# Splitting the weight units of an image tower with two DMA transfers and a negation

## The chip, the cores and the metric

The kernel runs on the 8 cores of one Trainium2 chip; each core works on one of 8 batch items, and no core exchanges data with another. The metric is the device time of the slowest core, in microseconds (us). A core has a matmul engine (TensorE, PE in the profile, with its weight loads as PEld), VectorE (DVE), ScalarE (ACT), GpSimd (POOL) and SyncE (SP), each with its own instruction queue, and 16 DMA engines that move data between memory and the core's SBUF. A DMA is issued from the queue of one of these engines and counts 16 on its semaphore when all of it has landed.

## The reference, cut to what matters

For each batch item: a state-space token mixer (exponentials, sines and a small sum for 256 channels and 512 steps), a class token put in front (257 tokens of 512), then attention and a product-key mixture, all in float32:

```python
qkv = einsum('bsh,hf->bsf', layernorm(h), w_qkv)          # 512 -> 3 x 16 heads x 128
scores = einsum('bhqd,bhkd->bhqk', q, k) / sqrt(128); probs = softmax(scores)
h = h + einsum('bsf,fh->bsh', einsum('bhqk,bhkd->bhqd', probs, v), w_o)
q = layernorm(h) @ Wq                                      # 4 heads x 2 halves x 64
final_scores, experts = top 8 of (top 8 of q1 . keys1) + (top 8 of q2 . keys2)
hidden = silu(einsum(x, e_down[experts])) * relu(final_scores)
out = h + einsum(hidden, e_up[experts])
```

The weights are the same for all cores. They are read in 50 units of [128, 1024] float32 (512 KB): units 0 to 15 hold the query and key weights of a head, 16 to 31 the value and output weights of a head (U_VO = 16), 32 and 33 Wq (U_WQ = 32), 34 to 49 e_up (U_UP = 34, LATE = 48). e_down comes in 32 further blocks of 256 KB ("down rows").

## The kernel before, in words

Products that must be exact to float32 are made of three matmuls on the fast type float32r (fp32r in the profile): a weight is split into a high part, its value rounded to fp32r, and a low part, the rest; so are the tokens (x_high, x_low), and `split_product` (L94) multiplies high by high, high by low and low by high. Unsplit float32 matmuls are used for units 0 and 1 (L880) and for units 34 to 47 (L1123).

`WeightStream` splits the units 2 to 33 and 48, 49. In the kernel before, a unit is loaded once by SP into one of four raw buffers (w_raw, L161), ScalarE rounds it into a high slot (`high`, L173) and VectorE subtracts the high part from the raw one into a low slot (`low`, L178). There are six slots of a high and a low part each, 8 KB per partition together. `load` may only overwrite a raw buffer when `low` of the unit four before is done. A slot is free again when the matmuls of its unit are done (`used`). Down rows are split in the same way (`DownRing`: L207, L213, L217).

The order on every engine is written out by hand. There are five stages. (1) The mixer: VectorE makes arguments, from 10.7 us on ScalarE computes exponentials and sines, the other engines of the core wait for these. (2) First layer norm, and the unsplit products of units 0 and 1. (3) The loop over 16 heads for queries, keys and scores ("the head loop" here): PE runs `project` on both halves of unit i, then `scores(i - 1)`; ScalarE copies the keys of head i (t_kh, L759), runs `high` for one or two units ahead (`split_at`), then the exponentials of head i - 1 (t_exp, L735), then the queries of head i + 1; VectorE runs `low` behind the query part. (4) The values and outputs ("the output loop"): PE runs `values(0)` to `values(4)`, `spread(0)`, `spread(1)` (L914, L915), `values(5)`, and then for each head h `output(h)`, `spread(h + 2)`, and from h = 3 on `values(h + 3)`. ScalarE runs `value_high` (t_vh, L748), a down row's `high` at odd h, `value` (t_v, L742) and `high` of unit 22 + h; VectorE runs `scale_values` (t_v_scaled, L816), `value_low` (t_vl, L820), `low` of unit 22 + h (L178) and at odd h a down row's `low` (L217). `output(h)` needs t_vl of h; t_vl needs t_vh, t_vh needs t_v_scaled, t_v_scaled needs `spread(h)` and, on VectorE's queue, everything ahead of it. (5) Second layer norm, Wq (units 32, 33), and the experts: 32 steps of down products, gates and up products, in which ScalarE and VectorE make the gates (e_v) and VectorE the weights (e_w, L1381 and L1382) that PE waits for.

GpSimd issues no DMA in the kernel before. It sets constants, waits for the mixer's end (`grown`), clears buffers (L684 to L690, L1410), and in stage 5 clears e_class_q (L1414), for which VectorE waits, and does four operations on e_chosen and d_low (L1417, L1420, L217).

## Time and profile before

| what | value |
|---|---|
| time, median of 3 runs | 377.88 us (375.45 to 377.96) |
| span of the profiled execution, slowest core (core 3) | 376.5 us (the only time given for it) |
| spans of the 8 cores | 370.9 to 376.5 us |
| PE busy | 297.1 us (79%) |
| DVE busy | 279.4 us (74%) |
| ACT busy | 234.6 us (62%) |
| POOL busy | 11.9 us (3%) |
| DMA traffic | 36.25 MB, 30.2% of 16 engines' span on SP's queue |

A busy share is a mean over stages with different limits; what ended an engine's wait is read in the timeline of the stage. In a timeline row stand the start in us, the duration in us, the engine, the source line, the operation with its output and inputs, the count and, in brackets, the engine's idle time before it and what released it. Matmuls overlap: a row of 0.28 us for one matmul goes with a pitch of about 0.12 us.

### The profile page before, as it was taken

To read this page: it belongs to the slowest core of one execution; us is meant where nothing else is said; L and a number is where in the kernel's file an instruction comes from. 1 tells how busy PE (TensorE), PEld (TensorE's weight loads), DVE (VectorE), ACT (ScalarE), POOL (GpSimd) and SP (SyncE) were. 2 spreads that over 40 slices of the span, in tenths; PEclk is the share of its full clock that TensorE was granted. 3 is DMA by queue.
4 is the path that set the end of the run, shared out by engine and by line. 5 is a ranking of instruction groups with operands and counts; after the bars stand their busy time and mean duration, and the time that the engine had idled before them with its cause. 6 is when DMAs were issued, how large, how long until landed. Compare 5 with 4: busy or idle time off the path is not lost.

```text
span 376.5 us, 7765 instructions; the slowest of 8 cores (370.9 to 376.5 us)
## 1 busy us (share of the span) xinstructions
PE 297.1 (79%) x2464; PEld 267.6 (71%) x2464; DVE 279.4 (74%) x589; ACT 234.6 (62%) x599; POOL 11.9 (3%) x19
## 2 busy tenths in 40 slices
PE   0122404697899999999789898899879999999975
PEld 0111304596788888877778897899869999998865
DVE  3999899566566766671566566778999988878973
ACT  0799995353576665562444543479867978769610
POOL 0000000400000000000000000000510000000000
PEclk9999999999699999999879999999999999999999
DMA  7100000008545353441155544000023455313302
GB/s 190 73 1 0 0 0 4 3 2 221 200 148 189 108 193 123 138 152 74 57 161 203 171 165 143 27 1 2 1 57 86 140 182 181 112 57 111 114 3 56
DMA packets 13255, 36.25 MB, mean 96 GB/s; under 512 B 1440, under 2 KB 2592, under 8 KB 13216
## 3 DMA queue, kind: packets, MB, share of 16 engines
q1 hardware_dynamic: 13216, 35.76, 30.2%
q8 instruction: 21, 0.34, 0.4%
q14 instruction: 18, 0.15, 0.2%
HBM read 35.23 MB, written 0.53 MB: 95 GB/s over the span
## 4 chain that ended last, share of the span: by engine, by line
PE 56%; ACT 15%; DVE 14%; issue 10%; DMA 3%; DVEq 0%; ACTq 0%; SPq 0%
PE psum L94 32%; PE psum L1123 9%; PE psum L901 4%; ACT m_z L483 4%; ACT m_angle L473 3%; DVE e_v L1295 3%; PE psum L1142 3%; PE psum L880 2%; DVE e_v L1300 2%; DMA w_raw<-weights 2%; PE psum L525 2%; ACT e_v L1203 2%; PE psum L562 2%; ACT w_high L173 2%; DMA m_inputs<-mix 1%
## 5 line engine op out<-in xcount | busy, mean ns | idle before, releaser
L1203 ACT ACTIVATE e_v<-e_second,e_first 128x128 f32<-128x128 f32 x224 | 68.6, 393 | 0.0
L1295 DVE SCALAR_TENSOR_TENSOR e_v<-e_v,e_tau 128x512 f32<-128x512 f32 x64 | 48.8, 781 | 8.9 <-ACT e_v L1203 8.3
L1123 PE MATMUL psum<-e_w,w_raw 128*128 128x258 f32 x224 | 53.4, 381 | 0.0
L94 PE MATMUL psum<-x_high,w_high 128*128 128x258 f32 x176 | 52.2, 297 | 0.0
L94 PE MATMUL psum<-x_low,w_high 128*128 128x258 f32 x176 | 50.4, 286 | 0.0
L94 PE MATMUL psum<-x_high,w_low 128*128 128x258 f32 x176 | 50.3, 286 | 0.0
L178 DVE TENSOR_TENSOR w_low<-w_raw,w_high 128x1024 fp32r<-128x1024 f32 x34 | 41.5, 1225 | 11.2 <-ACT w_high L173 11.2
L1123 PEld LDWEIGHTS psum<-e_w,w_raw 128*128 128x128 f32 x224 | 40.4, 190 | 4.6
L173 ACT CAST w_high<-w_raw 128x1024 fp32r<-128x1024 f32 x34 | 35.4, 1047 | 8.2 <-DMA w_raw<-weights 7.3
L94 PE MATMUL psum<-x_high,d_high 128*128 128x258 f32 x128 | 39.8, 311 | 0.0
L94 PEld LDWEIGHTS psum<-x_high,w_high 128*128 128x128 f32 x176 | 33.8, 192 | 7.2 <-issue 6.8
L94 PE MATMUL psum<-x_high,d_low 128*128 128x258 f32 x128 | 36.4, 284 | 0.0
L94 PE MATMUL psum<-x_low,d_high 128*128 128x258 f32 x128 | 36.3, 283 | 0.0
L94 PEld LDWEIGHTS psum<-x_low,w_high 128*128 128x128 f32 x176 | 34.0, 193 | 0.0
L94 PEld LDWEIGHTS psum<-x_high,w_low 128*128 128x128 f32 x176 | 33.9, 192 | 0.0
L514 PE MATMUL psum<-constants,m_uh 128*128 128x128 f32 x32 | 7.8, 424 | 24.6 <-DVE m_uh L405 13.4
L94 PE MATMUL psum<-t_vh,w_high 128*128 128x258 f32 x64 | 19.7, 309 | 7.8 <-DVE t_vl L820 7.8
L514 PEld LDWEIGHTS psum<-constants,m_uh 128*128 128x128 f32 x32 | 6.3, 223 | 26.1 <-issue 26.1
L94 PEld LDWEIGHTS psum<-x_high,d_high 128*128 128x128 f32 x128 | 24.3, 190 | 0.5
L1142 PE MATMUL psum<-constants,e_v 128*128 128x128 f32 x128 | 19.1, 273 | 7.0 <-DVE e_w L1382 4.6
L94 PEld LDWEIGHTS psum<-x_low,d_high 128*128 128x128 f32 x128 | 24.3, 190 | 0.5
L94 PEld LDWEIGHTS psum<-x_high,d_low 128*128 128x128 f32 x128 | 24.2, 189 | 0.0
(230 smaller groups left out, 687.6 us busy)
## 6 DMA issues: line engine op xcount, KB each, us to landing
w_raw<-weights SPq DMA_DIRECT2D x50, 512.0 KB, 3.5
d_raw<-down_rows SPq DMA_DIRECT2D x32, 256.0 KB, 3.6
out<-tokens SPq DMA_DIRECT2D x4, 129.0 KB, 2.9
m_inputs<-mix SPq DMA_DIRECT2D x1, 259.0 KB, 3.5
e_keys<-keys SPq DMA_DIRECT2D x2, 128.0 KB, 4.6
constants<-consts SPq DMA_DIRECT2D x1, 96.5 KB, 3.3
```

What stands on the lines that cost most here:

```text
L94: last = pe.matmul(out, w, v, start=start and n == 1, stop=stop and n == 3 * len(terms))
L173: act.copy(self.H[self.nth(u)[1]][:, :], self.RAW[:, u % self.RAWS]).then_inc(self.highs, 1)
L178: pool.tensor_tensor(self.L[slot][:, :], self.RAW[:, u % self.RAWS], self.H[slot][:, :].bitcast(F32), ALU.subtract).then_inc(self.lows, 1)
L473: last = act.activation(self.A[:, :, b], PS[:, 0, 0:NCH], ACT.Identity, bias=core.QUARTER, scale=float(b))
L483: last = act.activation(self.Z[:, :, b], PS[:, 0, NCH:2 * NCH], ACT.Exp, scale=float(b))
L514: last = pe.transpose(PS[:, self.TURN_BANKS[n % 4], a * P:(a + 1) * P], self.UH[:, g, a0 + a].rearrange("p n r -> p (n r)"), core.IDENT)
L525: last = pe.matmul(self.core.PS[32 * i:32 * i + 32, h // (NCH // 2), c:c + BLOCKS], self.Z[:, h], self.U[:, h], start=True, stop=True)
L901: last = pe.matmul(PS[0:HEADS, self.CP, 0:T], self.RW[:, t, h], self.E[:, h % 3, t, 0:T], start=h == 0 and t == 0, stop=h == HEADS - 1 and ...
L1123: last = pe.matmul(o, stream.raw(u, part, f), self.WF[:, c % self.WS], start=start, stop=stop)
L1142: last = pe.matmul(PS[:, self.G + c % 2, y * P:(y + 1) * P], self.V[:, (TT * rg + y) % self.VS, n, r], core.IDENT, start=n == 0, stop=n == ...
L1203: made = act.activation(self.V[:, i % self.VS, h, r], self.S2[:, y * KH + h], ACT.Identity, bias=self.S1[:, y * KH + h, rg * self.RG + r:r ...
L1295: dve.scalar_tensor_tensor(a, a, self.TAU[:, y * KH + h:y * KH + h + 1], a, ALU.is_ge, ALU.mult).then_inc(self.kept, 1)
```

## The change

The split of a unit takes another way. GpSimd's DMA queue reads the unit from memory into the high slot with a float32 to fp32r conversion on the way (`round_in`), ScalarE writes the negated high part into the low slot (`negative`), and a second transfer of GpSimd's queue reads the same unit from memory again and adds it to the low slot (`add_in`). So raw minus high stands in the low slot, and VectorE takes no part. The raw buffers serve only units 0, 1 and 34 to 47. The slots are eight instead of six, each with semaphores of its own; the scratch space of the software DMA rings is cut to 8192 bytes to make room for them.

The negations of units 2, 3 and 4 stand at the very head of ScalarE's queue, ahead of the mixer's exponentials; `negative(5 + i)` stands in head i of the head loop, and `negative(21 + h)` in head h of the output loop, where `high(22 + h)` stood. GpSimd's queue holds two roundings ahead: `add_in(u)`, then `round_in(u + 2)`.

```diff
-    RAWS, SLOTS = 4, 6
+    RAWS, SLOTS = 4, 8
     EARLY = 3
-    READY = 4
     WHOLE = 2
+    AHEAD = 2
...
+    def round_in(self, pool, u):
+        if u >= LATE:
+            pool.wait_ge(self.used, U_UP)
+        elif u - self.WHOLE >= self.SLOTS:
+            pool.wait_ge(self.used, u - self.SLOTS + 1)
+        pool.dma_start(self.H[self.slot(u)][:, :], self.source[u]).then_inc(self.highs[self.slot(u)], 16)
+
+    def negative(self, act, u):
+        n = self.slot(u)
+        act.wait_ge(self.highs[n], 16 * self.turn(u))
+        act.activation(self.L[n][:, :], self.H[n][:, :].bitcast(F32), ACT.Copy, scale=-1.0).then_inc(self.negated, 1)
+
+    def add_in(self, pool, u):
+        n = self.slot(u)
+        pool.wait_ge(self.negated, self.nth(u) + 1)
+        pool.dma_start(self.L[n][:, :], self.source[u], accum_op=ALU.add).then_inc(self.lows[n], 16)
+
+    def bring_early(self, pool):
+        units = range(self.WHOLE, self.WHOLE + self.EARLY)
+        for u in units:
+            self.round_in(pool, u)
+        for u in units:
+            self.add_in(pool, u)
+
+    def bring(self, pool):
+        first = self.WHOLE + self.EARLY
+        for u in range(first, first + self.AHEAD):
+            self.round_in(pool, u)
+        for u in range(first, U_UP):
+            self.add_in(pool, u)
+            if u + self.AHEAD < U_UP:
+                self.round_in(pool, u + self.AHEAD)
+
+    def wait_split(self, pe, u):
+        pe.wait_ge(self.lows[self.slot(u)], 16 * self.turn(u))
...
         as_g = lambda ap: wide(ap.rearrange("p (g n) -> p g n", g=2)[:, :, :, None], [P, 2, NST, 2])
+        for u in range(stream.WHOLE, stream.WHOLE + stream.EARLY):
+            stream.negative(act, u)
         act.wait_ge(self.args, 2)
...
             act.activation(a, a, ACT.Sin, scale=-TWO_PI).then_inc(self.rotations, 1)
-        stream.high(act, stream.WHOLE)
...
             act.copy(self.KH[:, i % 2], PS[:, self.K[i % 2], 0:TP]).then_inc(self.kh, 1)
-            for u in self.split_at(i):
-                stream.high(act, u)
+            stream.negative(act, stream.WHOLE + stream.EARLY + i)
...
-            if HEADS + stream.SLOTS + h < U_UP:
-                stream.high(act, HEADS + stream.SLOTS + h)
+            if HEADS + stream.WHOLE + stream.EARLY + h < U_UP:
+                stream.negative(act, HEADS + stream.WHOLE + stream.EARLY + h)
...
-            for u in self.split_at(i):
-                self.stream.low(dve, u)
...
-            if HEADS + self.stream.SLOTS + h < U_UP:
-                self.stream.low(dve, HEADS + self.stream.SLOTS + h)
...
         def values(i):
-            pe.wait_ge(stream.lows, stream.nth(U_VO + i)[0] + 1)
+            stream.wait_split(pe, U_VO + i)
...
             if c % 2 == 0 and LATE <= self.next_late(c) < UNITS:
-                stream.high(act, self.next_late(c))
+                stream.negative(act, self.next_late(c))
...
-            if c % 2 and LATE <= self.next_late(c - 1) < UNITS:
-                self.stream.low(dve, self.next_late(c - 1))
...
-    nc = bass.Bass("TRN2", target_bir_lowering=False)
+    nc = bass.Bass("TRN2", target_bir_lowering=False, dynamic_dma_scratch_size=8192)
...
             @block.gpsimd
             def _(pool):
                 mixer.gpsimd(pool)
+                stream.bring_early(pool)
                 pool.wait_ge(mixer.grown, 2)
                 attention.gpsimd_set(pool)
                 experts.gpsimd_set(pool)
+                stream.bring(pool)
+                for u in range(LATE, UNITS):
+                    stream.round_in(pool, u)
                 experts.gpsimd(pool)
+                for u in range(LATE, UNITS):
+                    stream.add_in(pool, u)
...
-                for u in range(stream.WHOLE + 1, stream.READY):
-                    stream.high(act, u)
...
-                for u in range(stream.WHOLE, stream.READY):
-                    stream.low(dve, u)
```

What this moves, at the three places that the prediction speaks of. At the very head of ScalarE's queue, before:

```order
L459 COPY m_round<-m_dr 128x256
L460 ACTIVATE m_tanh<-m_dr 128x128
L461 ACTIVATE m_e<-m_dr 128x128
L463 COPY m_round<-m_ang 128x256
L465 ACTIVATE m_er<-m_dr 128x128 x4
```

and now (L187 is `negative`, L491 the copy that was L459):

```order
L187 ACTIVATE w_low<-w_high 128x1024 x3
L491 COPY m_round<-m_dr 128x256
L492 ACTIVATE m_tanh<-m_dr 128x128
L493 ACTIVATE m_e<-m_dr 128x128
L495 COPY m_round<-m_ang 128x256
```

Three operations, each of which waits for a transfer, now stand ahead of everything that ScalarE does in the mixer.

On ScalarE where the output loop begins, before (the two L748 are `value_high(0)` and `value_high(1)`, then `value(4)`, and L173 is `high` of unit 22; unit 21 had its `high` in head 15 of the head loop):

```order
L213 CAST d_high<-d_raw 128x512
L748 CAST t_vh<-t_v_scaled 128x258 x2
L742 COPY t_v<-psum 128x258
L173 CAST w_high<-w_raw 128x1024
L748 CAST t_vh<-t_v_scaled 128x258
```

and now, where L187 is the negation of unit 21:

```order
L243 CAST d_high<-d_raw 128x512
L774 CAST t_vh<-t_v_scaled 128x258 x2
L768 COPY t_v<-psum 128x258
L187 ACTIVATE w_low<-w_high 128x1024
L774 CAST t_vh<-t_v_scaled 128x258
```

The rows read alike, but the unit is another: `values(5)`, which PE runs ahead of `output(0)`, takes unit 21, and it now waits for the transfer behind this negation.

On GpSimd at the end of the stream and the begin of the experts, before:

```order
L1410 MEMSET e_keys 128x1024
L1414 MEMSET e_class_q 128x512
L1417 TENSOR_TENSOR e_chosen<-e_chosen,e_pairs 128x512
L1420 TENSOR_TENSOR e_chosen<-e_chosen,e_beyond 128x512
L217 TENSOR_TENSOR d_low<-d_raw,d_high 128x512 x2
```

and now (L182 is `round_in`, L192 `add_in`; 60 of the 68 transfers stand ahead of these rows on the queue):

```order
L192 DMA w_low<-weights 128x1024 x2
L182 DMA w_high<-weights 128x1024 x2
L1433 MEMSET e_class_q 128x512
L1436 TENSOR_TENSOR e_chosen<-e_chosen,e_pairs 128x512
L1439 TENSOR_TENSOR e_chosen<-e_chosen,e_beyond 128x512
L247 TENSOR_TENSOR d_low<-d_raw,d_high 128x512 x2
L192 DMA w_low<-weights 128x1024 x2
```

The memset of e_class_q now stands behind the roundings of units 48 and 49, and these wait until the products of units 32 and 33 are done.

## Rows read from the trace of the kernel before

**Rows 1.** The page: span, busy time by engine, the two splitting operations.

```profile
span 376.5 us, 7765 instructions; the slowest of 8 cores (370.9 to 376.5 us)
PE 297.1 (79%) x2464; PEld 267.6 (71%) x2464; DVE 279.4 (74%) x589; ACT 234.6 (62%) x599; POOL 11.9 (3%) x19
...
L178 DVE TENSOR_TENSOR w_low<-w_raw,w_high 128x1024 fp32r<-128x1024 f32 x34 | 41.5, 1225 | 11.2 <-ACT w_high L173 11.2
L173 ACT CAST w_high<-w_raw 128x1024 fp32r<-128x1024 f32 x34 | 35.4, 1047 | 8.2 <-DMA w_raw<-weights 7.3
```

**Rows 2.** The chain of waits: start us, us, what ended last there.

```profile
87.61 6.06 DMA w_raw<-weights
...
106.75 4.15 PE psum L94 x33
110.90 0.97 PE psum L901 x4
```

**Rows 3.** The page's DMA queue, and landing times of w_raw (its tile view).

```profile
q1 hardware_dynamic: 13216, 35.76, 30.2%
...
DMA to landing us min/median/max: 3.2/3.5/9.3
```

**Rows 4.** Stretches: busy us by engine, granted clock, DMA share, GB/s.

```profile
5.00:10.00 5.00, 0.00 (x0) 0.00 (x0) 3.62 (x14) 0.00 (x0) 0.00 (x0) 1.00 1.01 247
...
178.50:233.00 54.50, 46.69 (x356) 45.16 (x355) 32.85 (x55) 25.73 (x48) 0.00 (x0) 0.94 0.46 151
```

**Rows 5.** Timeline of the start: SyncE's loads, ScalarE's first work.

```profile
1.97 1.84 SPq L161 DMA_DIRECT2D w_raw<-weights  x4
...
11.98 0.40 ACT L459 COPY m_round<-m_dr 128x256 f32<-128x256 f32 x1
...
17.38 1.06 ACT L478 ACTIVATE m_sin<-m_ang 128x1024 f32<-128x1024 f32 x1 [0.60 <-DVE m_ang L357]
```

**Rows 6.** Timeline of the first heads: GpSimd, ScalarE, PE.

```profile
74.67 0.95 POOL L1410 MEMSET e_keys<- 128x1024 f32 x1
...
93.75 1.04 ACT L173 CAST w_high<-w_raw 128x1024 fp32r<-128x1024 f32 x1 [1.70 <-DMA w_raw<-weights]
...
95.40 0.55 PE L94 MATMUL psum<-t_kh,t_qh 128*128 128x258 f32 x1 [3.47 <-ACT t_exp L735]
```

**Rows 7.** Cores; then lines L880 and L901 on core 2: ns, first and last start.

```profile
core 2: 376.3 us, clock 0.982
...
L880 PE MATMUL psum<-n_centred,w_raw x32: 378/380/529, 79.0 to 85.9; 128*128 128x258 f32 x32
...
L901 PE MATMUL psum<-t_exp,t_row_inverse x64: 377/381/391, 97.5 to 171.2; 128*16 128x257 f32 x64
```

**Rows 8.** Timeline where the output loop begins: PE, ScalarE, PE again.

```profile
178.49 0.29 PE L94 MATMUL psum<-x_high,w_high 128*128 128x258 f32 x1
...
181.87 1.05 ACT L173 CAST w_high<-w_raw 128x1024 fp32r<-128x1024 f32 x1 [0.80 <-PE psum L94]
...
186.60 0.42 PE L94 MATMUL psum<-t_vh,w_low 128*128 128x258 f32 x1
```

**Rows 9.** Timeline of a period of the output loop, and its last L173.

```profile
204.27 0.41 ACT L748 CAST t_vh<-t_v_scaled 128x258 fp32r<-128x258 f32 x1 [2.14 <-DVE t_v_scaled L816]
...
205.73 1.23 DVE L178 TENSOR_TENSOR w_low<-w_raw,w_high 128x1024 fp32r<-128x1024 f32 x1 [0.52 <-ACT w_high L173]
206.87 0.42 DVE L816 TENSOR_TENSOR t_v_scaled<-t_v,psum 128x258 f32<-128x258 f32 x1
...
223.16 1.04 ACT L173 CAST w_high<-w_raw 128x1024 fp32r<-128x1024 f32 x1
```

**Rows 10.** Timeline of the experts: VectorE's first MAX8, its last L178s, PE.

```profile
246.88 0.29 DVE L1264 MAX8 e_top<-e_first 128x8 f32<-128x128 f32 x1 [0.63 <-ACT e_second L1218]
...
359.40 1.23 DVE L178 TENSOR_TENSOR w_low<-w_raw,w_high 128x1024 fp32r<-128x1024 f32 x1
...
361.18 0.63 PE L1142 MATMUL psum<-constants,e_v 128*128 128x128 f32 x4 [2.03 <-DVE e_w L1382]
```

76 lines of the change are left out of this document (33 added, 43 removed).

## The prediction

> **What bounds the kernel now.** I read the page first, then the chain of waits, then the timeline of each stage that the change touches. The page shows that the operation taken off VectorE is worth 34 times 1.225 us = 41.5 us of its 279.4, while ScalarE's half, 34 times 1.047 us, is replaced by another pass of the same size [rows 1]. That is a sum of work, not of time: the chain shows which of it matters. In the head loop a period is 4.15 + 0.97 = 5.12 us long, all of it PE [rows 2], so VectorE's 1.2 us per head is worth nothing there. Three places are left. First, at the loop's start the chain is 6.06 us of "DMA w_raw" [rows 2]: ScalarE waits (1.70 us for one unit) for loads that could only start once the raw buffers were free, and PE stands 3.47 us [rows 6]. Second, the output loop: there the reader is to see one closed circle [rows 9]. ScalarE copies t_vh at 204.27 and then rounds a unit, VectorE subtracts it at 205.73, and only then scales the next value at 206.87, for which ScalarE's next t_vh waits. A head takes 3.75 us: from the first rounding of a unit there, at 181.87 [rows 8], to the last, at 223.16 [rows 9], it is eleven heads in 41.3 us. PE is busy 46.69 of 54.5 us in this stage [rows 4]. Third, the tail, where PE waits 2.03 us for e_w behind a subtraction of 1.23 [rows 10]. Against these three stands what is now queued behind a transfer.
>
> **The change part by part**, against the profiled span of 376.5 us. It lies 1.4 under the median of the runs (377.88) and 1.0 above the lowest (375.45), so I add 1 at the end.
>
> *The start, +3.5.* Before, ScalarE starts its copy at 11.98, and the exponentials and sines that follow are the chain for the next 35 us; the only slack is 0.60 [rows 5]. Now three negations stand ahead, each behind a rounding transfer. SP has issued its four raw loads of 512 KB by 3.8 us [rows 5], 2.46 MB with the two small ones, and between 5 and 10 us the 16 engines are full at 247 GB/s [rows 4]. GpSimd adds 3 times 0.524 = 1.57 MB. If the two queues share evenly from 3 us on, its bytes move at 124 GB/s and the third unit lands at 15.7; if GpSimd had all of it, at 9.4. I take 15, near the even share. The negation (1.05, as L173 [rows 1]) ends at 16.1, against 11.98 + 0.60: 3.5 us late, and nothing later on ScalarE gives it back. Bounds: 0 (landed by 11.4) and 8 (a converting transfer at half the even share for its last unit). The 1.28 us table load that now lies under the wait is inside this count.
>
> *The first heads, -4.6.* Units 2 to 4 are split long before 80 us, and the roundings of 5 and 6 are issued behind GpSimd's memsets, which end at 75.6 [rows 6], some 11 us ahead of their negations. ScalarE's waits go, and with them the slow clock of PE after its idle time: the first matmul there takes 0.55 us. Without a stall, after L880's first start come 7.2 us of L880, 9 + 24 + 9 + 12 matmuls at a pitch of 0.12 (6.5 us) and 0.4 of gaps, so L901 starts 14.1 us after L880. On core 2 it is 97.5 - 79.0 = 18.5 [rows 7], which is 4.4 too many. Core 2 ends at 376.3 [rows 7]; with as much off, it ends at 371.9, 4.6 below 376.5, and I let it stand for the slowest core. Bounds: -2 (a unit is still late) and -6.1 (all of the chain's DMA piece [rows 2]).
>
> *The head loop, 0.* GpSimd issues two transfers per 5.12 us and has two heads between the negation of u and that of u + 2, which waits for the rounding issued behind the first. Covered by PE's 5.12 us; if the cover went, each us of lateness over it would come sixteen times.
>
> *The output loop, +9.9.* This is where a wait takes the place of VectorE's work. `values(5)` takes unit 21. PE starts it at 178.49 [rows 8], with unit 21 split in head 15, and ends `output(0)`, 24 matmuls later, at 181.6. Now the negation of unit 21 stands behind `value(4)`. ScalarE is through with that at 181.87 - 0.80 = 181.07 [rows 8], so the negation ends at 182.1, then GpSimd issues the adding transfer, then it lands. Call this last step L. Nothing in the trace shows an adding transfer. The nearest rows are the plain loads: 3.5 us median, 9.3 in the crowd of the start [rows 3]; these are the two ends. A unit takes 30.2% of 376.5 us over 35.76 MB, times 0.524 MB = 1.67 us of the 16 engines [rows 3]. I take L = 6: 3.5, plus 1.67 for the part that it must also fetch, plus 0.8 for GpSimd's issue (twice SP's). PE then starts `values(5)` at 188.1 instead of 178.49. After far shorter idle times it runs matmuls of 0.42 instead of 0.28 us [rows 8], so the 24 matmuls until `output(0)` ends take 5.2 us (24 x 0.215) instead of 3.1: that end comes at 193.3. From there the circle through VectorE is open: t_vh no longer waits for a subtraction. ScalarE's next negation (unit 22) ends 3.3 us after `output(0)`, lands L later, and `values(6)` starts at 193.3 + 3.3 + 6 = 202.6. Then nine more value heads. PE alone would need 26 matmuls = 3.15 us each, so 0.6 less than now. But the transfers per head are one rounding, one adding and half a down row: 1.67 + 1.67 + 0.42 = 3.76 us of the 16 engines, if the adding one costs no more than a load. I take 3.7. After the last `values(15)` starts, 7 us are left (12 matmuls, then `output(13)` to `output(15)` with their latencies). End: 202.6 + 33.3 + 7.0 = 242.9, before 233.0 [rows 4]: +9.9. With L = 3.5 and 3.15 us per head the end is 232.8: 0. With L = 9.3 and 3.9 per head (3.3 + 9.3 us over three heads is 4.2) it is some 19 later.
>
> *The experts, -1.2.* e_class_q is cleared only after two issues of GpSimd that wait for the last Wq product; VectorE's first MAX8 (246.88 [rows 10]) then comes 1.5 us later, but VectorE idles 2 us in the next ten, waiting for ScalarE: 0 (bounds 0 and +1.5). At the tail the subtraction at 359.40 goes, and e_w and PE behind it come 1.2 us sooner; the second one is covered by PE. Units 48 and 49 have 5 us to spare.
>
> Sum: 376.5 + 3.5 - 4.6 + 9.9 - 1.2 = 384.1; with the 1 for the runs, **385**.
>
> One rule is weighed here. The row says that a plain load of a unit costs 1.67 us of the engines [rows 3], and the sum takes the same for the adding one. The Trainium skill, "Collectives: The Full Stack", section on the bandwidth ceiling, says that a reduction inside the DMA engines is slower than a copy because it needs two source reads on the same ring, measured at about half the copy's rate. No run here shows it yet; it is the second rival. The Trainium skill, "DMA: Bandwidth & Descriptors", section on the anatomy of a DMA, fits a transfer from GpSimd's queue as 2.0 us plus bytes over 436 GB/s, which is an estimate of 3.2 us for a unit; with it instead of 6 the output loop would come out even.
>
> **The rivals.**
> (a) *Quick transfers, faster.* L stays near a plain load's 3.5 to 4 us and the early units land by 11.4 us. For it: the engines are only 46% busy in the output loop [rows 4]. Then the start costs 0 to 1, the output loop 0 to +1, and 376.5 + 0.5 - 4.6 + 0.5 - 1.2 = 371.7, with the 1 added 372.7. It decides if L is under 4.2.
> (b) *The adding transfer occupies the engines twice.* A head then takes 1.67 + 3.34 + 0.42 = 5.4 us of them, more than PE's 3.15 and than the 3.75 of now: the queue becomes the bound of the output loop. Ten adding and eight rounding transfers with their down rows, 10 x 3.34 + 8 x 1.67 + 4 = 51 us from 197 on, bring `values(15)` to 248 and the end to 255, +22: 397. Against it: the head loop would need 5.4 of 5.12 us too, and I don't count that.
> (c) *A balance.* The first heads' gain of 4.6 and the tail's 1.2 pay a start of 1.5 and an output loop of +4 (L = 4.6): 376.5 - 0.3, with the 1 some 377. For it: all four terms are near their smaller halves.
> (d) *The split is not taken off at all*: excluded by the order of instructions, which has no subtraction of a unit on VectorE.
>
> **How the numbers follow.** Forecast (379 to 391): 0.45. (a) 0.20. (b) 0.17. (c) 0.18. The range must leave out at most 2 in 10: from 372, where (a) lies, to 397, where (b) lies, with about half of the 0.20 and half of the 0.17 outside. What a measurement of this kernel can tell from no change is about 1%, 3.8 us. Under 374.1: 0.20 from (a) and little else, 0.21. Between 374.1 and 381.7: (c) and the lower edge of the forecast, 0.23. Above: 0.56.
>
> **What would show it.** On ScalarE's row, its first negation's wait and the start of the copy that was at 11.98: 16 if right, 12 in (a). PE's first L901 14 us after L880. A PE idle time of about 10 us ahead of `values(5)`, released by the adding transfer; its landing time is L. The period of t_vh in the output loop: 3.7, with 3.15 in (a), 5.4 in (b), and the DMA share there near 1. VectorE's busy time near 238. PE's wait of 2.03 at 361 gone. The prediction is wrong above all if L isn't near 6, or if GpSimd needs longer than 1 us to issue a transfer: then the head loop is late too.

## The result and the profile after

The changed kernel takes 411.31 us (median of 5 runs, 408.4 to 426.96) against 377.88 (375.45 to 378.71): 1.088 times as long, 95% interval 1.082 to 1.094. Some executions of every kernel show a lower granted clock on the cores of one or both dies and take longer (426.96 us is one); ratios and intervals are of the others. The forecast was 385, its range 372 to 397. The direction was right; the loss is 33.4 us where some 7 were forecast.

The page of the slowest core, number 1: the span, its busy row of VectorE, PE, its clock and the DMA engines in 40 slices of 10.2 us, the two load queues, and the chain's shares.

```profile
span 407.6 us, 7730 instructions; the slowest of 8 cores (400.5 to 407.6 us)
PE 303.7 (75%) x2464; PEld 273.4 (67%) x2464; DVE 240.6 (59%) x555; ACT 233.0 (57%) x599; POOL 60.3 (15%) x87
PE   0013114699989999990948677789987999999986
PEclk9999999999999999996778988899999999999999
DMA  7940000077998998974099979723001264613151
...
q0 software_dynamic: 9792, 35.66, 38.1%
q1 hardware_dynamic: 8320, 17.94, 14.1%
...
PE 31%; DMA 28%; ACT 19%; DVE 10%; issue 9%; POOL 2%; DVEq 0%; ACTq 0%; POOLq 0%
```

VectorE is busy for 240.6 us, as foreseen ("near 238"). The digits show the rest (slices counted from 0): from slice 10 to 16, in the head loop, the DMA engines are at 8 and 9, from 20 to 25, in the output loop, at 7 to 9; PE has holes at slices 18 and 20, and from 18 to 25 its clock is at 6 to 9 tenths. Queue 0 carries the 68 transfers of GpSimd: 38.1% of 407.6 us is 155.3 us, 2.28 us of the 16 engines for each, against 1.67 for a load of the same size before [rows 3].

How long they take to land, and who waits (groups and issues of the same page; a row of issues ends with the median time from issue to landing):

```profile
L187 ACT ACTIVATE w_low<-w_high 128x1024 fp32r<-128x1024 f32 x34 | 35.9, 1058 | 73.1 <-DMA w_high<-weights 73.1
L94 PE MATMUL psum<-x_high,w_high 128*128 128x258 f32 x176 | 54.7, 311 | 27.9 <-DMA w_low<-weights 27.5
...
w_high<-weights POOLq DMA_DIRECT2D x34, 512.0 KB, 8.5
w_low<-weights POOLq DMA_DIRECT2D x34, 512.0 KB, 7.2
```

ScalarE's negations wait 73.1 us for rounding transfers, and PE waits 27.5 us for adding ones. Before, ScalarE's roundings had waited 7.3 us for loads in all, and VectorE's subtractions 11.2 us for ScalarE [rows 1].

Where the time went, stage by stage. The borders are first starts on PE: the first raw product (L880 before, L901 after), the first and the last column sum, `values(5)`, and the first mean of the second norm. Slowest core against slowest core (3 before, 1 after), and in brackets the difference of the means over all eight cores. In the kernel before two stages vary from core to core: the first heads take 16.9 to 19.9 us, the experts 143.3 to 147.2.

| stage | forecast | before | after | difference |
|---|---|---|---|---|
| start, to the first raw product | +3.5 | 80.3 | 86.1 | +5.9 (+5.8) |
| first heads, to the first column sum | -4.6 | 19.9 | 13.8 | -6.2 (-4.4) |
| head loop, to the last column sum | 0 | 73.5 | 78.2 | +4.7 (+4.2) |
| to `values(5)` | part of +9.9 | 4.8 | 15.7 | +10.9 (+10.4) |
| output loop, to the second mean | part of +9.9 | 54.4 | 71.7 | +17.3 (+16.0) |
| experts | -1.2 | 143.7 | 142.2 | -1.5 (-1.6) |

The sum is 31.1, the difference of the two spans. The chain of waits has it in a few pieces (start, length, what):

```profile
2.85 15.10 DMA w_high<-weights
...
93.51 6.76 DMA w_high<-weights
102.51 9.50 DMA w_high<-weights
114.25 9.14 DMA w_high<-weights
125.63 8.73 DMA w_high<-weights
136.96 8.53 DMA w_high<-weights
...
187.41 6.12 DMA w_low<-weights
...
204.88 11.38 DMA w_high<-weights
218.50 7.48 DMA w_high<-weights
228.22 8.96 DMA w_high<-weights
239.97 8.39 DMA w_high<-weights
250.05 7.05 DMA w_low<-weights
```

The pieces in the head loop tell the mechanism: a rounding transfer is issued, lands 8 to 9 us later, is negated, GpSimd issues the adding transfer of that unit and behind it the rounding of the unit two further on, which is the next piece of the chain. From 114.25 to 125.63 to 136.96 it is 11.4 and 11.3 us for two heads, 5.7 each, where PE needs 5.12 [rows 2]. I call this circle of issue, landing, negation and next issue the ring.

### The profile page after: what moved, and what is told of

It is laid out like the page before. It is cut to its first block, busy times and chain, and to the rows that moved or that the text cites. A ratio compares the mean times of both kernels' runs of the same rounds, so it can differ in the third digit from the quotient of the medians.

```text
span 407.6 us, 7730 instructions; the slowest of 8 cores (400.5 to 407.6 us)
## 1 busy us (share of the span) xinstructions
PE 303.7 (75%) x2464; PEld 273.4 (67%) x2464; DVE 240.6 (59%) x555; ACT 233.0 (57%) x599; POOL 60.3 (15%) x87
## 3 DMA queue, kind: packets, MB, share of 16 engines
q0 software_dynamic: 9792, 35.66, 38.1%
q1 hardware_dynamic: 8320, 17.94, 14.1%
## 4 chain that ended last, share of the span: by engine, by line
PE 31%; DMA 28%; ACT 19%; DVE 10%; issue 9%; POOL 2%; DVEq 0%; ACTq 0%; POOLq 0%
DMA w_high<-weights 25%; PE psum L94 16%; PE psum L1144 7%; ACT e_v L1224 4%; ACT m_angle L505 3%; ACT m_z L515 3%; DMA w_low<-weights 3%; ACT w_low L187 3%; DVE e_v L1316 3%; PE psum L1163 2%; DVE e_v L1321 2%; POOL w_low L192 2%; PE psum L556 1%; PE psum L922 1%; PE psum L593 1%
## 5 line engine op out<-in xcount | busy, mean ns | idle before, releaser
L187 ACT ACTIVATE w_low<-w_high 128x1024 fp32r<-128x1024 f32 x34 | 35.9, 1058 | 73.1 <-DMA w_high<-weights 73.1
L94 PE MATMUL psum<-x_high,w_high 128*128 128x258 f32 x176 | 54.7, 311 | 27.9 <-DMA w_low<-weights 27.5
L192 POOL DMA_DIRECT2D w_low<-weights x34 | 29.6, 871 | 234.6 <-ACT w_low L187 207.9
L1144 PE MATMUL psum<-e_w,w_raw 128*128 128x258 f32 x224 | 53.4, 381 | 0.0
L94 PE MATMUL psum<-x_high,w_low 128*128 128x258 f32 x176 | 52.1, 296 | 0.0
L94 PE MATMUL psum<-x_low,w_high 128*128 128x258 f32 x176 | 52.1, 296 | 0.0
L94 PEld LDWEIGHTS psum<-x_low,w_high 128*128 128x128 f32 x176 | 35.8, 203 | 0.0
L94 PEld LDWEIGHTS psum<-x_high,w_low 128*128 128x128 f32 x176 | 35.7, 203 | 0.0
L845 DVE TENSOR_TENSOR t_vl<-t_v_scaled,t_vh 128x258 fp32r<-128x258 f32 x16 | 6.8, 428 | 44.7 <-ACT t_vh L774 44.7
L823 DVE SCALAR_TENSOR_TENSOR t_ql<-psum,t_qh 128x258 fp32r<-128x258 f32 x16 | 6.8, 426 | 43.1 <-ACT t_qh L752 43.1
L182 POOL DMA_DIRECT2D w_high<-weights x34 | 27.0, 797 | 16.6 <-PE psum L94 16.3
```

Of the source, the lines that this page charges most:

```text
L94: last = pe.matmul(out, w, v, start=start and n == 1, stop=stop and n == 3 * len(terms))
L182: pool.dma_start(self.H[self.slot(u)][:, :], self.source[u]).then_inc(self.highs[self.slot(u)], 16)
L187: act.activation(self.L[n][:, :], self.H[n][:, :].bitcast(F32), ACT.Copy, scale=-1.0).then_inc(self.negated, 1)
L192: pool.dma_start(self.L[n][:, :], self.source[u], accum_op=ALU.add).then_inc(self.lows[n], 16)
L1144: last = pe.matmul(o, stream.raw(u, part, f), self.WF[:, c % self.WS], start=start, stop=stop)
```

## Experiments

**The head of ScalarE, the transfers' kind, the ring.** Four kernels. In every execution of them the granted clock of all cores is near 0.9 over the span, and 0.81 in the head loop (late negations, and roundings three ahead), so that the head loop takes 82 us of PE and hides what it cost in the changed kernel. The kernel before, beside them, was granted as little in part of its executions only (median 387.04 us, but 380.86 in one with 0.97 to 0.99 on all cores). Ratios to it here mix two clocks and show little; the four are compared with one another, outside the head loop.

*Late negations.* ScalarE negates units 2 to 4 behind its last sine.

```diff
-        for u in range(stream.WHOLE, stream.WHOLE + stream.EARLY):
-            stream.negative(act, u)
         act.wait_ge(self.args, 2)
...
             act.activation(a, a, ACT.Sin, scale=-TWO_PI).then_inc(self.rotations, 1)
+        for u in range(stream.WHOLE, stream.WHOLE + stream.EARLY):
+            stream.negative(act, u)
```

> The changed kernel with one edit: ScalarE negates units 2 to 4 not ahead of the mixer's first copy but behind its last sine. Theory (the three waits at the head of ScalarE are the start's cost): the copy that started at 19.0 us goes back to about 12, PE's first raw product (L901, 86.1 us) comes 5.8 us earlier, near 80.3, and the time falls from 411.3 to about 405.5. Rival (a later split of units 2 to 4 is late for the first heads, or the shared memory traffic of the start is what costs): the first raw product stays near 86, or the stage between it and the first column sums grows from 13.8 us to 18 and more, and the time stays within 2 us of 411.

Measured: 413.27 us, ratio 1.079 (1.065 to 1.092). The copy is back at 11.56 us, but PE's first raw product starts at 81.3 (mean of the cores), against 84.2 in the changed kernel and 83.6 in the kernel with roundings three ahead (below), which has the old start and this clock: 2.3 to 2.9 us of the 5.8. PE's growth passes (runs of 128 small matmuls each at the end of the mixer) wait, in its timeline, for no engine, just while the three adding transfers run (their packets fill the queue from 61.5 to 70.8 us):

```profile
60.88 1.91 PE L556 MATMUL psum<-m_u,m_z 128*32 128x16 f32 x127 [0.74 <-issue]
67.47 1.91 PE L556 MATMUL psum<-m_u,m_z 128*32 128x16 f32 x128 [4.68 <-issue]
72.14 1.37 PE L556 MATMUL psum<-m_u,m_z 128*32 128x16 f32 x86 [2.76 <-issue]
```

Before, these waits are 1.3 to 2.2 us, the longest of them:

```profile
65.95 1.91 PE L525 MATMUL psum<-m_u,m_z 128*32 128x16 f32 x128 [2.21 <-issue]
```

The DMA queues tell what PE waits for. Queue 8, "instruction", brings a packet of 16 KB between the passes, over the same 16 engines. First this kernel's queues from 62.8 to 65 us, then from 65 to 66.1, then those of the kernel before from 63 to 65 (packets, MB, share of the 16 engines):

```profile
q0 software_dynamic: 127, 0.45, 104.8%
```

```profile
q0 software_dynamic: 50, 0.20, 98.5%
q8 instruction: 1, 0.02, 5.4%
```

```profile
q8 instruction: 1, 0.02, 2.8%
```

In the kernel before, the packet starts 0.25 us before the pass ends (63.49 against 63.74); here it starts at 65.08, 2.3 us after the pass has ended at 62.79, as the engines are full of the adding transfers. In both, PE goes on 1.4 to 1.6 us after the packet is over. So it is on all eight cores: in the wait ahead of this pass (at 67.47 and 65.95 us in the rows) the packet starts 2.1 to 3.6 us after PE's last matmul here and 0.2 to 0.8 us ahead of its end in the kernel before, and 1.3 to 1.6 us after the packet's end PE runs again.

*All plain, all rounding.* In the first, the same 68 transfers are plain copies (the edit shown); in the second only the adding ones are changed, to rounding ones. The products are wrong in both.

```diff
-        pool.dma_start(self.H[self.slot(u)][:, :], self.source[u])...
-        pool.dma_start(self.L[n][:, :], self.source[u], accum_op=ALU.add)...
+        pool.dma_start(self.H[self.slot(u)][:, :], self.source[u].bitcast(F32R))...
+        pool.dma_start(self.L[n][:, :], self.source[u].bitcast(F32R))...
```

> The changed kernel with the same 68 transfers in the same places on GpSimd's queue, but as plain copies of 512 KB: neither rounding nor accumulation (high and low parts are then both the weights themselves; the products are wrong). Theory (a transfer that converts or accumulates holds the 16 engines longer than a copy of the same bytes: 38.1% of 407.6 us over 68 transfers is 2.28 us each against 1.68 for one of SP's queue): the share of queue 0 falls to about 28% of the span (1.68 us each), landings fall from 8.5 and 7.2 us toward 4 to 5, the period of the adding issues in the head loop goes from 5.42 to the 5.1 of PE, and the time falls to 390 to 397, the start (about 6 us) and the late negation of unit 21 staying. Rival (the doubled traffic itself, 54 MB instead of 36, is the cause): 2.28 us each, and 409 to 413 us.

> The changed kernel with the adding transfers replaced by rounding ones of the same source and target (no accumulation; the low part is then the whole weight and the products are wrong). If the accumulation is what costs: queue 0 costs as little per transfer as plain copies do, and the time is that of the plain kernel, 390 to 397. If the rounding is what costs, or both alike: queue 0 stays near 2.3 us per transfer and the time near 411. By the changed kernel's landings (8.5 us median of the rounding, 7.2 of the adding transfer) I lean to the rounding: about 405 to 411.

Measured: ratio 1.054 (1.037 to 1.072) and 1.054 (1.037 to 1.070). Queue 0 and the landings, of the plain kernel first (span 402.1 us), then of the rounding one (401.2 us):

```profile
q0 software_dynamic: 9792, 35.66, 28.8%
...
w_high<-weights POOLq DMA_DIRECT2D x34, 512.0 KB, 6.3
w_low<-weights POOLq DMA_DIRECT2D x34, 512.0 KB, 5.0
```

```profile
q0 software_dynamic: 9792, 35.66, 30.7%
...
w_high<-weights POOLq DMA_DIRECT2D x34, 512.0 KB, 6.5
w_low<-weights POOLq DMA_DIRECT2D x34, 512.0 KB, 5.6
```

A plain copy costs 28.8% x 402.1 / 68 = 1.70 us of the 16 engines, a rounding one 30.7% x 401.2 / 68 = 1.81. I had leaned to the rounding as the dear one; it is the accumulation. The doubled traffic alone, rival of the first expectation, is not the whole cause: the bytes are the same in all three, and the output loop is 61 us in both (mean of the cores) instead of 71 in the late-negations kernel.

*Roundings three ahead.* `AHEAD = 2` becomes 3.

> The changed kernel with the rounding transfers issued three units ahead of their adding ones instead of two. Theory (the 16 engines are full: share 0.92 in the head loop, 0.87 in the output loop): earlier issues only queue up, landings of the rounding grow from 8.5 to some 12 us, and the time stays within 3 us of 411. Rival (a serial ring is the bound: negation, issue of the adding one, issue of the rounding one behind it, 8.5 us to landing, negation, once per two units): the waits of ScalarE for roundings (84 us in 27) mostly vanish, the head loop takes 74 us again instead of 78.8 and the output loop some 10 less, and the time falls to about 396 to 400.

Measured: ratio 1.057 (1.045 to 1.070). My theory fell: queue 0 is as full as in the changed kernel (38.6%), and the roundings land after 8.6 us as they did, not after 12, but ScalarE's waits for them go from 51.3 us (the late-negations kernel) to 3.2, and the output loop from 71.4 to 61.7 (means of the cores). The rival, the serial ring, holds.

**The ring and unit 21 at the full clock.** In the kernels from here on the granted clock is 0.95 and more over the span. First the changed kernel once more, as a measure.

> The changed kernel unaltered, as the measure for the three beside it (the granted clock in the head loop differs between chips: 1.0 in the changed kernel's first profile, 0.8 in the profiles of the four runs since). Both theories: 1.07 to 1.09 of the time before. If 0.8 is granted there here too, PE's head loop takes 82 us, which covers the late roundings (they took 78.2 us on a PE that needs 73.3), and the ratio is near 1.075.

Measured: 412.0 us, 1.088 (1.084 to 1.092). I had laid the 0.8 to the chip; but two later kernels on that same chip (adding transfers after the growth, one head later) were granted 0.98 and more on every core in their profiles, so it is not the chip alone.

*Unit 21 early.*

```diff
         probability(HEADS - 1)
         value(1)
+        stream.negative(act, HEADS + stream.WHOLE + stream.EARLY)
...
-            if HEADS + stream.WHOLE + stream.EARLY + h < U_UP:
-                stream.negative(act, HEADS + stream.WHOLE + stream.EARLY + h)
+            if HEADS + stream.WHOLE + stream.EARLY + h + 1 < U_UP:
+                stream.negative(act, HEADS + stream.WHOLE + stream.EARLY + h + 1)
```

> The changed kernel with one edit: ScalarE negates unit 21 behind value(1) instead of behind value(4), and each unit after it one place earlier too. Theory (the wait of PE ahead of values(5), 11.0 us on core 1 between the first spread and values(5), is the late negation plus one adding transfer of 7 to 8 us): that wait falls to 0 to 3 us, and the time by 8 to 10 us. Rival (the output loop is bound by the engines' share, so that what is not waited there is waited two heads later): the stage from values(5) to the last output grows by as much, and the time stays within 3 us.

Measured: 398.25 us, 1.052 (1.048 to 1.056), 13.75 us less. The wait ahead of `values(5)`, in PE's timeline, is the 10.38 us of the changed kernel (first row) and here 3.16 (second fence). The output loop did not grow, it fell to 64.5 us (mean 65.2, against 70.9); every later unit is negated, and so issued, a place earlier too.

```profile
193.77 0.55 PE L94 MATMUL psum<-x_high,w_high 128*128 128x258 f32 x1 [10.38 <-DMA w_low<-weights]
```

```profile
186.56 0.36 PE L94 MATMUL psum<-x_high,w_high 128*128 128x258 f32 x1 [3.16 <-DMA w_low<-weights]
```

*Both edits.*

> The changed kernel with both edits: roundings three units ahead, and unit 21 negated behind value(1). Theory of the serial ring: the output loop (values(5) to the second mean) took 61.2 us with the roundings three ahead, against 71.8 before; with the boundary gone as well the sum of both edits, some 17 to 20 us under the changed kernel. Theory of full engines (a rounding transfer 1.81 us of the 16 engines and an adding one 2.75, 4.98 us per head with the down rows against the 3.15 of PE in the output loop): the second edit brings at most 5 us more than the first one alone did, since the ten adding and eight rounding transfers behind values(5) need 46 us of the engines.

Measured: 384.54 us, 1.015 (1.011 to 1.020): 27.5 us less than the changed kernel, more than I expected of either theory. The head loop is what I had left out: here, at full clock, it takes 73.0 us instead of 77 to 81 on the cores. Output loop 58.8.

*GpSimd negates units 2 to 4.* Both edits, with these passes on GpSimd ahead of the adding transfers and off ScalarE.

```diff
+            n = self.slot(u)
+            pool.wait_ge(self.highs[n], 16 * self.turn(u))
+            pool.tensor_scalar(self.L[n][:, :], self.H[n][:, :].bitcast(F32), -1.0, None, ALU.mult).then_inc(self.negated, 1)
             self.add_in(pool, u)
```

> As the kernel with both edits, and units 2 to 4 are negated by GpSimd, not by ScalarE, so that nothing of the stream stands at the head of ScalarE and the adding transfers still run before 30 us. Moving the three negations behind ScalarE's last sine gave only 2.3 us of the 5.8 at PE's first raw product: PE's growth passes at 61 to 72 us then stood behind 'issue' 4.68 and 2.76 us instead of 2.21 and 1.94, while the adding transfers ran. Theory (those transfers delayed PE's instructions): the first raw product starts near 78.5, 5 us before that of the kernel with both edits, and the time falls by 5 us more, to about the time of the kernel before (ratio 0.99 to 1.02). Rival (the growth passes are late for another reason, or GpSimd's passes over 128x1024 slow VectorE's chain by as much): first raw product at 81 or later, 2 us or less.

Measured: 383.04 us, 1.011 (1.004 to 1.017); the first raw product at 82.3 (mean). The rival holds. GpSimd's timeline on core 6, then VectorE's:

```profile
13.72 3.12 POOL L201 TENSOR_SCALAR w_low<-w_high 128x1024 fp32r<-128x1024 f32 x1
17.38 0.90 POOL L192 DMA_DIRECT2D w_low<-weights  x1 [0.55 <-POOL w_low L201]
18.00 3.11 POOL L201 TENSOR_SCALAR w_low<-w_high 128x1024 fp32r<-128x1024 f32 x1
```

```profile
13.88 1.51 DVE L373 TENSOR_SCALAR m_t<-m_ang 128x512 f32<-128x512 f32 x1
...
17.90 3.50 DVE L385 TENSOR_SCALAR m_t<-m_ang 128x512 f32<-128x512 f32 x1
```

Before, these two VectorE operations take 0.42 and 0.37 us. The second now ends 0.29 us after GpSimd's pass (21.40 and 21.11 us); the first lies at the start of a pass and ends inside it. 3.50 us is the extreme, seen on two cores; on the others these operations take 0.71 to 1.61 us. Over the eight cores, 14 of the 16 end 0.27 to 0.29 us after a pass does. That this is what still makes the start late fits, but no run shows it by itself.

*Adding transfers after the growth.* Both edits; ScalarE negates late, as in the first experiment, and GpSimd issues the three adding transfers no longer in `bring_early` but only when the mixer has grown.

```diff
                 pool.wait_ge(mixer.grown, 2)
+                for u in range(stream.WHOLE, stream.WHOLE + stream.EARLY):
+                    stream.add_in(pool, u)
                 attention.gpsimd_set(pool)
```

> The changed kernel with the roundings three ahead and unit 21 negated behind value(1), and for units 2 to 4: negated by ScalarE behind its last sine, and their adding transfers issued only once the mixer has grown (some 72 us), ahead of GpSimd's memsets. With GpSimd's own negations (2.77 to 3.12 us each at 10 to 21 us) VectorE's m_ang came 3.1 to 5.3 us late for ScalarE's sine; with the adding transfers at 58 to 66 us PE's growth passes were late. If both readings hold, neither is left, PE's first raw product starts at about 78.5 (mean of the cores; 84.2 in the changed kernel, 82.3 with GpSimd's negations), and the ratio is 1.00 instead of 1.011. Rival (three more roundings in the first 10 us are themselves what makes the start late, through the loads of the mixer's inputs): first raw product at 81 or later, ratio 1.01.

Measured: 378.29 us, ratio 0.999 (0.996 to 1.002). The first raw product starts at 78.4 us (mean of the cores), the time before. The three roundings still run in the first 10 us, so that the expectation's rival is out. With all mended, the change is worth nothing: the first heads give 4.4 us (mean; 5.9 on the slowest cores), and the stage to `values(5)` (6.3 instead of 4.8, mean) and the output loop (58.2 instead of 54.3, mean) take them back.

**What the adding transfer costs.** The changed kernel without its 34 adding transfers (PE waits for the negation only).

```diff
         pool.wait_ge(self.negated, self.nth(u) + 1)
-        pool.dma_start(self.L[n][:, :], self.source[u], accum_op=ALU.add).then_inc(self.lows[n], 16)
...
-        pe.wait_ge(self.lows[self.slot(u)], 16 * self.turn(u))
+        pe.wait_ge(self.negated, self.nth(u) + 1)
```

> The changed kernel without its 34 adding transfers: PE waits for the negation only (the low part is then minus the high part, and the products are wrong). It tells the rounding transfer's own cost: by the kernel with 68 rounding transfers it is 1.81 us of the 16 engines, so queue 0 takes 34 x 1.81 = 61.5 us, about 16% of the span, landing in 4 to 5.5 us instead of 8.5. The adding one is then 155.3 - 61.5 = 93.8 us over 34 = 2.76 us. Time: the head loop goes back to 73 us from 78.2, the wait ahead of values(5) from 11 to about 3.5 us, the output loop to some 52 to 55 from 71.8: 407.6 - 5 - 7.5 - 18 = 377 for the span, 380 for the runs (ratio 1.005), the start's 5.8 us still in. Rival (the rounding is the dear one, 2.3 us or more): queue 0 at 78 us or more, and a ratio of 1.02 and more.

Measured: span 371.3 us, and 372.9 and 373.4 us in two executions, without an interval. The queue and the landing:

```profile
q0 software_dynamic: 4896, 17.83, 16.7%
...
w_high<-weights POOLq DMA_DIRECT2D x34, 512.0 KB, 4.4
```

16.7% x 371.3 / 34 = 1.82 us for a rounding transfer. The adding one is (155.3 - 62.0) / 34 = 2.74 us of the 16 engines, 1.6 times a plain copy. It is no effect of the crowd: the first three adding transfers of the late-negations kernel run with nothing beside them but single instruction packets, and take 53.4% of 16.0 us (57 to 73 us), 2.85 us each. The head loop takes 73.0 us with the ring still two long, since a rounding now lands in 4.4 us and not in 8.5. So the ring was long enough for quick transfers, and a longer one is enough for slow ones: the loss in the head loop was their product. The output loop takes 46.8 us here (mean), less than the 51.5 of the next kernel, which has a second transfer that only rounds: the second transfer costs time there whatever its kind.

*Rounding in place of adding, in the kernel with the adding transfers after the growth.* Its products are wrong too.

> The kernel whose adding transfers of units 2 to 4 come after the mixer's growth, roundings three ahead and unit 21 early (ratio 0.999), with every adding transfer replaced by a rounding one to the same place (the low part is then the whole weight; wrong products). Theory (engine time is what is left in the output loop: 2.76 + 1.81 + 0.42 = 4.99 us per head there, share of the engines 0.94, PE waits 11.3 us for adding transfers): with 1.81 for 2.76 a head needs 4.04 us, PE's waits fall to 4 us or less, the stage from values(5) to the second mean from 58.4 to 52 to 54, ratio about 0.985. Rival (the hand-overs bound it, or PE's clock after them): 57 to 58 us, ratio 0.995 to 1.0.

Measured: span 365.0 us, 366.63 us in that one execution, without an interval. From `values(5)` to the second mean it takes 51.8 us instead of 58.4, and PE's waits for the low halves, from the head loop's end on, are 3.6 instead of 11.3 us. Most of what is left in the output loop is engine time, not the hand-overs.

**VectorE's place in the output loop before.** *One head later:* the kernel before, splitting each unit one head later.

```diff
-            if HEADS + stream.SLOTS + h < U_UP:
-                stream.high(act, HEADS + stream.SLOTS + h)
+            if h and HEADS + stream.SLOTS + h - 1 < U_UP:
+                stream.high(act, HEADS + stream.SLOTS + h - 1)
...
-                self.stream.low(dve, HEADS + self.stream.SLOTS + h)
+                self.stream.low(dve, HEADS + self.stream.SLOTS + h - 1)
```

> The kernel before with one edit: in the output loop ScalarE and VectorE split the unit one head later, so that its slot has been free since the head before. The trace of before has, per head, end of output(h), then the rounding 1.04, then the subtraction 1.23, then t_v_scaled 0.42, t_vh 0.41, t_vl 0.43, then output(h + 2). Theory (what VectorE's subtraction cost there was its place behind the wait for the slot, not its 1.2 us): the loop goes from 3.75 to PE's 3.15 to 3.3 us per head, the stage from values(5) to the second mean from 54.4 to about 49, ratio 0.985 to 0.99. Rival (VectorE's and ScalarE's work per head, 2.4 and 2.2 us with their hand-overs, is itself the bound): 54 again, ratio 0.995 to 1.0.

Measured: 379.68 us, 1.004 (1.000 to 1.008). No gain (the stage takes 53.8 us instead of 54.3): the wait for the slot was not the circle. ScalarE still stands 1.5 to 2.1 us per head for VectorE's scaled value, and two heads, one without and one with a down row, take 7.45 us (202.05 to 209.50), 3.73 each, the period of before:

```profile
202.05 0.41 ACT L748 CAST t_vh<-t_v_scaled 128x258 fp32r<-128x258 f32 x1 [2.13 <-DVE t_v_scaled L816]
202.37 1.04 ACT L173 CAST w_high<-w_raw 128x1024 fp32r<-128x1024 f32 x1
203.31 0.36 ACT L742 COPY t_v<-psum 128x258 f32<-128x258 f32 x1
205.21 0.41 ACT L748 CAST t_vh<-t_v_scaled 128x258 fp32r<-128x258 f32 x1 [1.54 <-DVE t_v_scaled L816]
...
209.50 0.41 ACT L748 CAST t_vh<-t_v_scaled 128x258 fp32r<-128x258 f32 x1 [2.14 <-DVE t_v_scaled L816]
```

*VectorE one head behind ScalarE as well:* `low` takes `... + h - 2`, for `h > 1`.

> The kernel before with the later split in the output loop, and VectorE's subtraction one more head behind ScalarE's rounding, so that VectorE never waits for a rounding of the same head. Theory (the circle of 3.73 us was t_vh 0.32, rounding 1.04, subtraction 1.23, every second head a down row's two passes, then t_v_scaled 0.42, each waiting for the one ahead): VectorE's own work, 0.41 + 0.43 + 1.23 + 0.34 with one hand-over of 0.65, is 3.1 us per head, PE's is 3.15, so the stage goes from 54.4 (53.8 with the first lag) to 49 to 50, ratio 0.985 to 0.99. Rival (VectorE's and PE's sums are so near each other that hand-overs hold it at 3.6 and more): 53 to 54, ratio 0.995 to 1.0.

Measured: 372.44 us, 0.987 (0.982 to 0.992). The stage went to 44.5 us, 9.9 less than before and 5 less than I expected: PE is busy for 42.7 of 44 us of it. The circle was ScalarE's rounding followed by VectorE's subtraction of the same unit within one head. Of the 9.9 the experts' stage took part back: 144.8 to 151.7 us on the cores, against 143.3 to 147.2 (why, below).

*Early loads:* the kernel before with units 4 and 5 loaded early, into the raw buffers of units 2 and 3, which are split between the mixer's two placements.

```diff
+    def buf(self, u):
+        return u if u < self.RAWS else (u + self.WHOLE) % self.RAWS
...
-                for u in range(stream.RAWS):
+                for u in range(stream.RAWS + 2):
                     stream.load(sp, u)
                 sp.wait_ge(mixer.grown, 2)
...
```

> The kernel before with one edit: units 2 and 3 are split between the two placements of the mixer's tokens, where ScalarE and VectorE stand 4 to 5 us, and units 4 and 5 are loaded into their raw buffers at once, not into those of units 0 and 1. Theory (the first heads' 18.4 to 19.9 us between the first raw product and the first column sums are waits for these two loads): that stage falls to 14 us, and the ratio to about 0.985 to 0.99. Rival (the loads then disturb the end of the mixer, or unit 6 is late in their place): 16 us and more there or a later first raw product, ratio 0.995 to 1.0.

Measured: 374.67 us, 0.989 (0.983 to 0.996). The first heads take 15.0 to 15.9 us on the cores, against 16.9 to 19.9.

*Two pairs of edits:* early loads with the first lag, and with both lags.

> The kernel before with both edits, the later split in the output loop and the early loads. They touch stages that don't overlap, so both theories add up: ratio 0.97 to 0.98 if each is right by itself, and the product of the two ratios in any case.

> The kernel before with that and with the early loads of units 4 and 5 (ratio 0.989 by themselves). If both theories hold: 0.975 to 0.98, 370 us, the fastest of all here. If the circle is something else: 0.989 to 0.994, as the two earlier edits together gave.

Measured: 376.0 us, 0.994 (0.991 to 0.997), the product of the two ratios and no more, and 368.02 us, 0.975 (0.969 to 0.980). In the second, ScalarE, VectorE and PE wait at the border to the experts in a row; its waits from 211 to 222 us (total, times, longest):

```profile
ACT d_high L216 <- DMA d_raw<-down_rows: 6.6, 2, 5.3
...
PE psum L565 <- ACT n_squares L590: 4.3, 1, 4.3
DVE d_low L220 <- ACT d_high L216: 3.1, 1, 3.1
```

Down row 15 was issued at 212.6 us: SP's queue had it behind loads of units, and these wait for the subtractions that now come two heads later.

*Down rows one place earlier in SP's queue,* on top of the early loads and both lags.

```diff
-                    c = (u - stream.RAWS) // 2 - 1
+                    c = (u - stream.RAWS) // 2
...
```

> The kernel before with the early loads, the two lags, and SP's loads of down rows one place earlier each (row 15 was issued at 212.6 us, behind loads of units that wait for the lagged subtractions; ScalarE stood 5.29 us for it and PE 4.29 behind ScalarE). Theory (this order is what grew the experts' stage from 143.5 to 144 to 152 us): that stage is 143 to 145 us on all cores and the ratio 0.955 to 0.965, some 363 us. Rival (the late start of the row is only one of several late things): 0.97 and more.

Measured: 363.75 us (363.33 to 364.64), ratio 0.962 (0.959 to 0.965), the fastest of all here and faster than both kernels. The experts' stage is 142.8 to 145.8 us on the cores. The page's rows, PE at 8 and 9 tenths from slice 8 to 24:

```profile
span 362.4 us, 7765 instructions; the slowest of 8 cores (359.4 to 362.4 us)
...
PE   0103224589899999999999998999599999999976
PEclk9999999999999999999999999999989999999989
```

## Why the prediction was wrong, step by step

**The start, +3.5: mis-sized.** The third rounding landed at 17.95 us instead of 15, and the copy started at 19.0 instead of the 16.1 foretold. 5.8 us of it reached PE, inside the bound of 8. What was mis-sized is the landing: the two queues at once took until 17.95 us. That three waiting negations at the head of ScalarE are the cause is shown by the pair of late negations and adding transfers after the growth. The first alone gave back only half, as it moved the adding transfers onto PE's growth passes, whose instruction packets then came late.

**The first heads, -4.6: right.** 13.8 us from the first raw product to the first column sum, 14.1 foretold; ScalarE's waits were gone.

**The head loop, 0: the step that failed first.** I took PE's 5.12 us as cover and gave the ring two heads for it, but never added the ring up: landing, negation, two issues. That is 11.3 us with a landing of 8.5 against 10.24. The row that spoke of the landing was there: 9.3 us was my upper bound [rows 3], and I used it for the adding transfer only. At 4.4 us, or with three units ahead, the step would have been right. The sign that I gave for a late head loop, an issue of over 1 us, did not come: GpSimd's issues took 0.80 and 0.87 us.

**The wait ahead of `values(5)`: right.** PE stood 10.38 us, released by the adding transfer, where I had said about 10; from GpSimd's issue at 187.41 it took 6.1 us to land (L = 6).

**The output loop behind it: the step that cost most.** From `values(5)` to the second mean I had 54.8 us; it took 71.7. The term was 3.7 us per head, from 1.67 + 1.67 + 0.42. The adding transfers from unit 22 (issued at 202.91) to unit 31 (250.05) are nine heads in 47.1 us, 5.2 each. Two things make that, each shown by itself: the engines need 1.82 + 2.74 + 0.42 = 4.98 us per head, and the ring is two units long. In the order in which I made the edits, the early unit 21 took 7.2 us off this stage (71.7 to 64.5), the longer ring 5.7 (64.5 to 58.8), and transfers without accumulation 6.6 (58.4 to 51.8). The shares depend on the order: the longer ring alone took 9.7 (71.4 to 61.7, means).

**The rivals.** Rival (b) had the kind of mechanism right, an adding transfer that holds the engines longer, at 3.34 us instead of 2.74. I gave it 0.17 because "the head loop would need 5.4 of 5.12 us too": that was no argument against it but a loss to be counted, and the head loop did get longer. The Trainium skill, "Collectives: The Full Stack", section on the bandwidth ceiling, ascribes about half the copy's rate to a reduction because of its second source read. The runs agree in direction, with 1.6 and not 2 times a plain copy's 1.70 us. Rival (a) fell: no adding transfer landed in under 5.3 us. Rival (c) fell with it: the start cost 5.9 us instead of 1.5, the output loop 28 instead of 4.

**The experts, -1.2: right in size** (-1.5; PE waits 1.04 us for e_w instead of 2.03, so the wait is halved and not gone). But the stage varied from 143.3 to 147.2 us between the cores before, so that the size is no proof.

**The reading of before.** That VectorE's subtraction closed the output loop's circle was right [rows 9], and a true gain lay in it: 9.9 us. But it was to be had by an order, not by taking the subtraction off. What I had put at 3.15 us per head for PE alone is what the kernel with both lags reaches (on its slowest core the starts of t_vh at 200.20, 203.27 and 206.42 are 3.07 and 3.15 us apart).

## What to carry to other kernels

Before a split or a conversion is moved into transfers, add up two sums per period of the loop: the engine time of all its transfers by kind (here 1.70 us plain, 1.82 rounding, 2.74 adding for 512 KB), and the ring from one transfer's issue over its landing in a full queue to the issue that waits for it, divided by the units it runs ahead. Here either one over the period became the bound, though in the output loop no compute engine was full. And where two engines pass one piece of work to each other within a period, shift one of them by a period before taking work away; then look at what in the load queue stands behind the shifted step. Where an "issue" wait grows beside full DMA engines, look at the instruction queues of the page.

## What the runs showed of the hardware

- An accumulating transfer of 512 KB from HBM into SBUF took 2.74 us of the 16 engines, a rounding one (f32 to fp32r) 1.82, a plain one 1.70 (from the queue's share in three kernels). With all of them in flight the rounding ones landed after 8.5 us (median), alone in the queue after 4.4.
- The engines' share stood at 1.02 over the whole head loop of the kernel with the adding transfers after the growth, and PE lost nothing there (73.0 us): a full share is no stall by itself.
- VectorE's TENSOR_SCALAR over 128x512 went from 0.37 to 3.50 us beside a GpSimd pass of 3.11 us over 128x1024, on two of eight cores; on the other six it took 0.74 to 0.95, and on all eight it ended 0.27 to 0.29 us after a pass. The Trainium skill, "SBUF — State Buffer", section on who interferes with whom, says that such an operation can take the port pair that VectorE and GpSimd share, and that the loser waits for the whole instruction. The trace of this operation agrees, but the one ahead of it ended inside a pass on two cores (1.51 us instead of 0.42), and another of the same size ran unhindered inside one (0.42 us at 16.57 us on core 0).
- PE's instructions come over the same 16 DMA engines: between two growth passes of 128 matmuls lies a packet of 16 KB of the queue "instruction", and PE goes on 1.2 to 1.6 us after its end, in each of four kernels on all eight cores. With free engines the wait is 0.7 to 2.2 us; while three adding transfers filled them (share 1.05) the packet came 2.1 to 3.6 us after PE had run dry, and PE stood 4.7 to 5.8 us. Moved behind the passes, the adding transfers cost the start nothing (first raw product at 78.4 us).
- At a granted clock of 0.81 the head loop takes 82.3 us, at the full clock 73.0, with PE full in both. A loss that hides under PE's time at the lower clock, as the late roundings did, is seen only at the higher one.
